# The product of inverse softmax sum and own-group selector moves from GpSimd to VectorE

### Which function is being tuned?

```python
x16 = x.astype(jnp.float16).astype(jnp.float32)
qh = x16.reshape(B * N, k, nheads, headdim)
scores = jnp.einsum('bihd,bjhd->bhij', qh, qh) / np.float32(np.sqrt(headdim))
attn = jax.nn.softmax(scores, axis=-1)
out = jnp.einsum('bhij,bjhd->bihd', attn, qh).reshape(B * N, k, total)
fused = out @ W_lin.T + b_lin
```

### Which lines change?

The scale operation is taken out of GpSimd's program and put into VectorE's, right behind the reciprocal that makes its input, one slot earlier than before. It waits there for the reciprocal and, from the third step on, for the expand that read the same buffer two steps before. GpSimd's expand, unchanged, now waits for a semaphore that VectorE raises.

```diff
@@ gpsimd_program
-        def scale(x):
-            pool.wait_ge(S["inverse_ready"], x + 1)
-            pool.tensor_tensor(oz[:, x % 2, :, :], iz[:, x % 3, :].unsqueeze(2).to_broadcast([P, GB, PB]),
-                               own[:, :].unsqueeze(1).to_broadcast([P, GB, PB]), ALU.mult).then_inc(S["own_scaled"], 1)
-
         def expand(x):
 
             pool.wait_ge(S["own_scaled"], x + 1)
@@
             if before is not None:
-                scale(before)
                 expand(before)
             if x is not None:
                 shift(x)
@@ vector_program
             dve.reciprocal(iz[:, x % 3, :], zs[:, x % 2, :]).then_inc(S["inverse_ready"], 1)
 
+        def scale(x):
+            dve.wait_ge(S["inverse_ready"], x + 1)
+            if x >= 2:
+
+                dve.wait_ge(S["probs_ready"], x - 1)
+            dve.tensor_tensor(oz[:, x % 2, :, :], iz[:, x % 3, :].unsqueeze(2).to_broadcast([P, GB, PB]),
+                              own[:, :].unsqueeze(1).to_broadcast([P, GB, PB]), ALU.mult).then_inc(S["own_scaled"], 1)
+
@@
                 add_up(old)
                 invert(old)
+                scale(old)
             if step_at(s - FLIP) is not None:
                 flip(step_at(s - FLIP))
```

### What did one profiled run look like?

One profiled execution on the slowest core, in us unless ns is written; L12 is line 12 of the kernel. 1 busy time (PEld: TensorE's weight loads), 2 busy tenths in 40 slices (PEclk: granted clock), 3 DMA queues, 4 the chain that ended last, 5 costly groups with the idle time before them and its releaser, 6 DMA issues.

```text
span 354.8 us, 12493 instructions; the slowest of 8 cores (342.3 to 354.8 us)
## 1 busy us (share of the span) xinstructions
PE 281.1 (79%) x4996; PEld 202.1 (57%) x4996; DVE 221.4 (62%) x772; ACT 150.6 (42%) x475; POOL 146.4 (41%) x297
## 2 busy tenths in 40 slices
PE   1417456688799869899897979899999998659993
PEld 1415215556687758778787974366666765335441
DVE  5997898996778996788869953422332243246111
ACT  4943758435555556657665851011111111122111
POOL 4781446847997569655796740400000000000000
PEclk9999865679599969999899975999888889978898
DMA  3367404400556253601788796359999999999000
GB/s 35 29 166 218 142 0 76 82 15 3 122 124 163 68 121 78 127 27 33 176 205 221 223 303 209 84 171 284 297 306 258 289 266 317 314 321 350 25 0 15
DMA packets 95615, 55.54 MB, mean 157 GB/s; under 512 B 57731, under 2 KB 76399, under 8 KB 95558
## 3 DMA queue, kind: packets, MB, share of 16 engines
q1 hardware_dynamic: 94054, 54.46, 56.8%
q10 hardware_dynamic: 1504, 0.29, 0.4%
HBM read 48.70 MB, written 0.26 MB: 138 GB/s over the span
## 4 chain that ended last, share of the span: by engine, by line
PE 53%; DVE 15%; POOL 11%; issue 5%; ACT 4%; DMA 1%; ACTq 0%; POOLq 0%; DVEq 0%
PE ps_qk L1656 8%; PE ps_acc L1716 5%; PE ps_v L1676 4%; PE ps_acc L1207 3%; POOL pn L882 3%; PE ps_v L1207 3%; DVE ring L1257 3%; PE ps_acc L1946 3%; POOL dif L757 2%; PE ps_qk L1931 2%; POOL ring_vo L757 2%; ACT unused L919 2%; PE ps_t L1092 2%; DVE fs L1369 2%; DVE ring L1236 2%
## 5 line engine op out<-in xcount | busy, mean ns | idle before, releaser
L882 POOL TENSOR_TENSOR pn<-e,oz 128x480 f32<-128x480 f32 x44 | 44.8, 1018 | 3.4
L1388 DVE STREAM_TRANSPOSE pt<-pn 128x512 f32<-128x512 f32 x44 | 29.8, 678 | 15.4 <-POOL pn L882 12.9
L1908 POOL MEMSET e_mhalf<- 64x1 f32 x1 | 0.1, 97 | 82.5 <-DVE x L1851 82.5
L869 POOL TENSOR_TENSOR e<-fs,mx 128x160 f32<-128x160 f32 x44 | 20.6, 468 | 27.0 <-DVE mx L1373 26.9
L987 ACT ACTIVATE e<-e 128x160 f32<-128x160 f32 x44 | 14.8, 337 | 39.8 <-POOL e L869 39.7
L1183 PE MATMUL ps_pt<-wc,ring 128*128 128x32 f16 (+1 forms) x352 | 24.4, 189 | 0.0
L1182 PE MATMUL ps_pt<-wc,ring 128*128 128x32 f16 (+1 forms) x352 | 24.3, 188 | 0.0
L1182 PE MATMUL ps_o<-wc,ring 128*128 128x32 f16 (+1 forms) x352 | 24.2, 188 | 0.0
L1183 PE MATMUL ps_o<-wc,ring 128*128 128x32 f16 (+1 forms) x352 | 24.2, 188 | 0.0
L1763 ACT ACTIVATE a_v<-ps_v 128x256 f32<-128x256 f32 x8 | 3.1, 385 | 48.0 <-PE ps_v L1676 48.0
L1818 DVE COPY a_raw<-ps_qk 128x512 f32<-128x512 f32 x8 | 5.5, 692 | 26.8 <-PE ps_qk L1656 26.8
(11 more groups left out here) (410 smaller groups left out, 821.8 us busy)
## 6 DMA issues: line engine op xcount, KB each, us to landing
ring<-L_attn_wkv SPq DMA_DIRECT2D x40, 256.0 KB, 5.4
ring<-L_ffn_ew SPq DMA_DIRECT2D x36, 256.0 KB, 11.4
ring<-L_attn_wq SPq DMA_DIRECT2D x20, 256.0 KB, 5.3
ring<-L_attn_wo SPq DMA_DIRECT2D x20, 256.0 KB, 6.0
ring_qk<-L_attn_wq SPq DMA_DIRECT2D x12, 256.0 KB, 4.0
ring_qk<-L_attn_wkv SPq DMA_DIRECT2D x12, 256.0 KB, 3.9
ring_vo<-L_attn_wkv SPq DMA_DIRECT2D x12, 256.0 KB, 5.0
ring_vo<-L_attn_wo SPq DMA_DIRECT2D x12, 256.0 KB, 5.8
```

What stands on the lines that cost most here:

```text
L869: pool.tensor_tensor(e[:, x % 3, :, :], fs[:, x % 2, :, :], mx[:, x % 2, :].unsqueeze(2).to_broadcast([P, GB, K]), ALU.subtract).then_inc( ...
L882: pool.tensor_tensor(pn[:, x % 2, :, 0:PB * K].rearrange("p u (i k) -> p u i k", i=PB), e[:, x % 3, :, :].unsqueeze(2).to_broadcast([P, GB ...
L1388: dve.transpose(pt[:, x % 2, :], pn[:, x % 2, :, :].rearrange("p u c -> p (u c)")).then_inc(S["pt_ready"], 1)
```

### How long did it take before?

| what | value |
|---|---|
| median of 3 runs | 355.51 us (353.95 to 366.54) |
| time of the profiled execution | 356.99 us |
| its span, slowest core | 354.8 us |
| VectorE busy in the span | 221.4 us (62%) |
| GpSimd busy in the span | 146.4 us (41%) |
| TensorE busy in the span | 281.1 us (79%) |
| VectorE busy in 80 to 120 us | 31.21 of 40 us |
| GpSimd busy in 80 to 120 us | 32.82 of 40 us |
| VectorE busy in 160 to 200 us | 33.33 of 40 us |
| GpSimd busy in 160 to 200 us | 29.00 of 40 us |

### What was expected?

The prediction took the 44-step graph stage as bound by VectorE, GpSimd and, late, TensorE in turn. Terms of +4.8 and -1.5 us, plus 0.7 us for collisions, led to 359.5 us, range 355 to 367 us.

### What happened to the run time?

New time over old: 1.0518, so slower.

The changed kernel took 372.62 us (median of 4, 370.48 to 373.46) beside 361.02 us (353.95 to 370.02) for the kernel before. The ratio is 1.0518, with an interval of 1.0409 to 1.0627. That ratio compares two executions of the changed kernel (372.75 and 373.46 us), in each of which four cores, two on either die, had a low granted clock, with the two fastest of before (353.95 and 355.51 us).

A forecast was written before the change was run, and what follows sets the result against it.

The forecast's parts named there:

- Steps paced by VectorE lose 0.28 us each: Graph stage, between VectorE's reciprocal and transpose: the moved product adds about 0.28 us in some 17 steps, +4.8 us.
- Steps paced by GpSimd hide the product and win 0.1 to 0.15 us each: Graph stage: VectorE waits 0.43 us for the expand and hides the product; some 11 steps win, -1.5 us.
- In steps paced by VectorE the product gets in ahead of the expand, by 0.05 us: Behind GpSimd's shift: product ready at 73.61 us, expand due at 73.66 us, so the product was expected first.
- The forecast rival: Expand first, product stands 1.0 us, some 17 steps lose 1.3 us: about 375 us, half 366; slower by over 2%, chance 0.32.
- The sum: Graph stage: +4.8 us from VectorE's steps, -1.5 us from GpSimd's, nothing from TensorE's: +3.3 us, plus 0.7 us for collisions.
- two inputs in SBUF: VectorE operations of this kind, the moved product included, seem to stand until GpSimd's instruction ends; 261 elements took 1.20 us.

### Why the prediction missed

The main cause of the measured 5.2% is not in the diff. About one point of it is; the rest is TensorE's granted clock in the attention and expert stages, for which the prediction had put no change at all. In the profiled execution cores 0, 1, 4 and 5 took 123.0 to 125.0 us for these stages and cores 2, 3, 6 and 7 took 140.7 to 143.5 us, at a granted clock of 1.00 on core 4 against 0.81 on core 2 in the stretch from 255 to 295 us. The kernel before falls into it as well: its slowest execution, 373.66 us, had a mean clock of 0.83 to 0.88 on cores 0 to 3 and of 0.91 to 0.94 on cores 4 to 7. In three comparisons, on different occasions, 2 of 4, 0 of 17 and 7 of 13 executions of the kernel before took more than 366 us, and 4 of 4, 1 of 12 and 2 of 8 of the changed kernel. In the first of them the changed kernel was compared with the two of before that did not. Repeats of the unchanged pair gave 0.84% (0.23 to 1.45) and 0.88% (0.43 to 1.32), about 3 us. The page "TensorE: Matmul & The Clock Gate" of the Trainium skill, in its section "Seeing it yourself", tells of a peak-current limiter that holds a clock of 13/16, 0.81, for a whole die. The low rate agrees with the 0.81 of core 2; the extent does not, since cores 0 and 1 of the same die kept a clock of 0.98 and 1.00 from 225 to 300 us while cores 2 and 3 had 0.84.

What the change itself does, step by step of the prediction:

- **Steps paced by VectorE lose 0.28 us each.** A pitch is the distance from one transpose to the next, one step. Right to 0.05 us where nothing else runs: the pitch went from 2.16 to 2.48 us and from 2.28 to 2.61 us. Wrong for two steps of this kind that have differences behind GpSimd's shift: they went from 2.16 to 3.29 us and from 2.28 to 3.42 us, 1.13 us each, as the product took 1.05 us there. Wrong too for the steps in which VectorE makes one-hots, which went from 3.81 to 3.70 us: their first one-hot ran beside the expand and stood anyway (four of them took 1.89 us before and 1.49 us after), so the product used time that had been lost.
- **Steps paced by GpSimd hide the product and win 0.1 to 0.15 us each.** This is the step that failed in the mechanism. With two differences a step won 0.34 us (3.71 to 3.37 us). With one it lost 0.56 us (2.73 to 3.29 us), because the product starts 0.05 us behind the differences and stands for them: 1.04 us instead of 0.21 us. A reciprocal of 48 elements in the same place took 0.45 us in each of 44 steps, and these steps then took 2.65 us.
- **In steps paced by VectorE the product gets in ahead of the expand, by 0.05 us.** The outcome came, but it was never a race. The expand that follows oz reads this very product and waits for its semaphore, so it can't begin first: it waited 0.30 us for the product, and in all steps of all cores it began at least 0.07 us behind the product's end. The forecast rival (the expand gets in first and 17 steps lose 1.3 us) was thus excluded by the change itself, and the 0.05 us decided nothing. By its own terms it would also have given 376 us, and 367.5 us for half of the steps, not 375 and 366 us. A loss of nearly that size did come in two steps, 1.13 us each, from differences. I had looked only at where the expand follows the shift, and not at where the differences do.
- **Left out:** taking oz off GpSimd moves the expand 0.35 us forward behind the power operation, ahead of a one-column operation of VectorE. That went from 0.16 to 0.88 us twice, and the two steps grew by 1.0 us each, of which this is 0.72 us. With the reciprocal instead of the product the one-column operation took 0.88 us too, so this is a price of relieving GpSimd.
- **The sum.** Forecast were +4.0 us; measured on one chip were 2.2 us at the end of the graph stage and 0.88%, 3.1 us, in time. Step by step, what grew comes to +10.3 us and what shrank to -8.2 us, against +4.8 and -1.5 us forecast. So that the net came near the forecast is partly luck: terms of the wrong size cancelled.
- **The predicted time and range.** 359.5 us was built on a kernel before of 355.5 us. The step that failed for the measured 372.62 us is the silent one: that the stages behind the change would take what they took in the executions of 354 us. The spread of before, 353.95 to 366.54 us, stood in the table, and a range ending at 367 us allowed for that clock or for the change, but not for both.

What stands and what doesn't was also read too narrowly. I put it down to two inputs in SBUF. Splitting the product into three multiplications with one tensor input each made the kernel 5.5% slower than before, and its graph stage ended at 246.4 us. Three pieces took 0.51 us alone and 2.15 us beside two differences, where two of them stood for one each. The page "SBUF — State Buffer" of the Trainium skill, section "Who interferes with whom", says that VectorE and GpSimd share one pair of ports as an exclusive lock, that whoever issues first keeps it for the whole instruction, and that both an operation with two SBUF inputs and a `tensor_scalar` in a two-port mode can take it. The traces agree on who stands: 1.04 us for the product begun 0.05 us behind the differences, and 1.02 and 1.09 us for single pieces that take 0.23 us alone. In which mode the pieces ran, no trace here shows.

Open stays what draws the low clock in an execution. A later start of the late stages does not explain it: where both kernels ran side by side, the kernel before ended its graph stage 2.2 us earlier and yet took more than 366 us in 7 of 13 executions, the changed kernel in 2 of 8. With the reciprocal in place of the product 7 of 8 had cores with a low clock, so an influence of the kernel is not excluded either. A product with an input in PSUM was not tried.

### What carries over to other kernels?

Before moving a small operation to an engine that stands while the other one works, read from the timeline, for every kind of step, what the other engine is running in the 0.05 us before its new start; 0.21 us of work became 1.04 us. Strike from that list whatever has to wait for the moved operation itself: it can't be in the way. Look also at what moves up in the queue that it leaves, since that can now get ahead of somebody else's small operation. And when a kernel on all cores differs by several per cent, compare first the stages that the diff does not touch: if they differ by a lower granted clock, more executions of both kernels show whether the change has a part in it.

### What did the runs show that I had not expected?

- The low clock came mostly by pairs of cores. In the changed kernel's first profile cores 2 and 3, and 6 and 7, had a granted clock of 0.84 to 0.85 from 225 to 300 us, and the others 0.98 to 1.00. In its other three executions the cores with spans above 364 us were 0 and 1; 0 to 5; and 0, 1, 6 and 7. It is no rule: in its later execution of 371.05 us cores 4, 5 and 7 had a mean clock of 0.86 to 0.87 and core 6 had 0.90.
- A reciprocal on VectorE costs by the element: 0.25 us for 16 and 0.45 us for 48, where the product of 48 took 0.21 us.
- A product that stands gets in between two back-to-back instructions of GpSimd: none took longer than 1.14 us, also where two differences ran for 2.03 us. Of the 1056 pieces of 16 elements, with one tensor input each, one took 2.13 us, across the ends of two instructions of GpSimd, and none of the others took over 1.09 us.
